# One DMA for x, and the first residual added by PE in the head output's bank

## The chip, the cores and the metric

The kernel runs on all 8 cores of one Trainium2 chip. Each core computes one of the 8 sequences of the batch (256 tokens of 256 features), with its own copy of all weights; nothing passes between cores. The metric is the device time of the slowest core in microseconds (us). Engines: PE (TensorE, matrix products and transposes into PSUM), DVE (VectorE), ACT (ScalarE), POOL (GpSimd, which cannot read PSUM), SP (issues loads and stores). A "bank" is one of the eight PSUM banks.

## The reference

```
x = x + attn_a(layernorm(x))   # attn_a: multi-query attention, 16 heads of 16, then an MLP
x = x + ffn(layernorm(x))      # gate and up with 8-bit weights, silu, down
x = x + attn_b(layernorm(x))   # one head of 256
x = x + ffn(layernorm(x))

attn_a(x):
    h = ln(x) * g1 + b1
    q = h @ wq + bq; k, v = split(h @ wkv + bkv)
    attn = causal_softmax(q k^T / 4) v
    x = attn @ wo + bo + x                       # the residual that this change moves
    h = ln(x) * g2 + b2
    return gelu(h @ wfc + bfc) @ wproj + bproj + x
```

All inputs are float32; the products split each operand into a high and a low part and add three products.

## The kernel before

Tokens are cut into two halves of 128, the index `i` of a step. A table, `ORDER` (line 53), lists the steps of the whole program; each engine's block walks the same list and issues its share of each step, in that order, strictly one after the other on its own queue. Semaphores tie the queues. The part that matters here is

```
    wo.0 bn2.0 wo.1 var2.0 bn2.1 var2.1 ln2.0 ln2.1 mqk.0 warm.4 tr2.0 wvo.0.0 tr2.1 wvo.0.1 warm.5
```

The steps of this stretch, for half i:
- `ts.i`: PE has transposed the attention's output; ACT rounds it (`ao_hi`, L554), DVE takes the rest (`ao_lo`, L760).
- `wo.i`: PE multiplies by `wo` into bank 3 (half 0) or 4 (half 1), six products at L897. DVE then adds `base[1]`, the normalised input plus the bias `bo`, into `cur[1]` (L813, shown as `wo_raw`, whose memory it uses).
- `bn2`, `var2`, `ln2`: DVE takes statistics of `cur[1]` (L705), aggregates them, adds epsilon (`veps`, L716); POOL raises to the power of −1/2 (`rstd`, L455); DVE normalises into `hn` (L721).
- `mqk`: PE multiplies two weight matrices of the later attention (`wqk`), four fp32 products of 256 columns into bank 3. It depends on no token, only on its bank. `wvo.0` does the like into bank 4.
- `warm.n`: products of zeros that keep PE occupied, of 512 columns each; `warm.4` has three.
- `tr2.i`: PE transposes `hn`; ACT and DVE scale and split it (`in_hi`, `in_lo`) for `fc.0`, the first feed-forward layer, after which `proj.0` multiplies by `wproj`.

Before PE fills a bank, `emptied` waits for the last reader of what the bank held; `last_read` names that reader's semaphore and count. For `wo` it is `cur_ok[1]`, the addition on DVE.

Preparation of weights is hung behind steps by tables. `ACT_PREP` lists chunks that ACT rounds (L510) and negates (L513): behind `ts.1` the four chunks of `wproj`. `POOL_PREP` lists accumulating DMAs, issued by POOL, that turn each negated half into the low part (L435, `wproj_lo`): the first half of `wproj` behind `raw.1`, so ahead of `var2.0` on POOL, the second behind `fc.0`. Each waits for two more negated chunks on ACT.

At the head SP issues two DMAs of 128 KB for `x`, one a half, then `wkv`, `wq` and the other loads. DVE takes statistics of half 0 (`bn1.0`), copies nine small selectors from the identity (`select`), and takes those of half 1 (`bn1.1`). ACT rounds `wkv` and `wq` when they land, and its next work is to scale the transposed halves (`tr1`, L533).

Of the kernel before, what the change touches and what calls it, by code (L numbers as in the profile page):

```python
# [15 lines left out]
ALU = mybir.AluOpType  # L16
# [13 lines left out]
HALVES = S // P  # L30
# [56 lines left out]


ACT_PREP = {"start": ["wkv0", "wq0"], "sm.1": ["wo0", "wfc0"], "raw.1": ["wfc1", "wfc2", "wfc3"],
            "ts.1": ["wproj0", "wproj1", "wproj2", "wproj3"]}  # L90

DVE_PREP = {"var1.1": ["wkv"], "sm.2": ["gate.m0", "gate.m1", "gate.g0"], "mt.2": ["gate.s0", "gate.g1", "gate.s1"],
# [17 lines left out]
def build(nc, x, columns, rows, wq, wkv, wo, wfc, wproj, w_qk_t, w_v, w_out_t, gate_w, up_w, down_w, out):  # L110
    ctx = ExitStack()
    with ctx:  # L112
# [3 lines left out]
        def sem(name):  # L116
            return ctx.enter_context(nc.semaphore(name))

        def halves(name):
            return [sem(f"{name}_{i}") for i in range(HALVES)]  # L120
# [94 lines left out]
        def bank(step, i, r=0):  # L215
            b = BANK[(step, i)]
            return banks[b[r] if isinstance(b, tuple) else b]
# [11 lines left out]
        grid8 = {n: sem(f"grid8_{n}") for n in shapes8}  # L229
        summed8 = {n: sem(f"summed8_{n}") for n in shapes8}  # L230
        rounded8 = {n: [sem(f"rounded8_{n}_{c}") for c in range(2)] for n in shapes8}
        x_loaded, stored = halves("x_loaded"), halves("stored")
        consts_step, consts_ok = sem("consts_step"), sem("consts_ok")
        zeros_ok, m_clear, sel_clear, ones_ok = sem("zeros_ok"), sem("m_clear"), sem("sel_clear"), sem("ones_ok")
        dve_step, base2_begun = sem("dve_step"), sem("base2_begun")
# [38 lines left out]
        def done(key, r=0):  # L274
            return pe_done[half_of(*key, r)], DONE_AT[(*key, r)] + 1
# [36 lines left out]
        def last_read(step, i, r):  # L312

            if step == "sm":
                return max_ok[i], r + 1
            if step == "st":
                return exped[i], r + 1
            if step == "mt":
                return m_ok[i], r + 1
            if step == "pv":  # L320
                return raw_ok[0 if i == 0 else 1], 1
            if step == "ta":
                return attn_ok[i], 1
            if step == "vp":
                return v_ok, 1
            if step == "k":
                return k_lo_ok, 1
            if step == "wvo":
                return (wvo_ok, bvo_ok)[r // 2], 1
            if step == "tw":  # L330
                return wqk_ok, r + 1
            if step == "mqk":
                return mqk_ok, 1
            if step == "cq":
                return cq_ok[i], 1
            if step == "q":
                return q_lo_ok, r + 1
            if step == "selk":
                return kst_ok, 1
            if step == "selq":  # L340
                return qst_ok, r + 1
            if step in AFFINE:
                return affine[i], int(step[2]) * (i + 1)
            if step in SPLITS:
                return split_lo(step, i, r)
            if step == "fc":
                return gelu, r + 1
            if step in FFN:
                return (silu_ok, fused)[r % 2], FFN[step] + r // 2 + 1
            if step == "sb":  # L350
                return sb_exp[i], 1
            if step in ("down", "dv"):
                return scaled_ok[r], 1 if step == "down" else 2
            if step == "proj":
                return cur_ok[2][r], 1
            return {"wo": cur_ok[1], "out": cur_ok[4]}[step][i], 1


        FILLS = [(s, i, r) for (s, i), parts in ITEMS if (s, i) in BANK for r in parts or range(parts_of(s, i))]
# [9 lines left out]
        def chunk(t, n, of=2):  # L369

            width = t.shape[1] * t.shape[2] // of
            return flat(t)[:, width * n:width * n + width]
# [4 lines left out]
        def tokens(i):  # L377
            return slice(P * i, P * i + P)
# [7 lines left out]
        @block.sync  # L386
        def _(sp):
            def load(name, dst, src):
                sp.dma_start(dst, src).then_inc(loaded[name], 16)

            def tiles(ap):
                return ap.rearrange("(k p) n -> p k n", p=P)

            for i in range(HALVES):
                sp.dma_start(x_in[:, i, :], x[0, tokens(i), :]).then_inc(x_loaded[i], 16)
            load("wkv", raw["wkv"][:, :, :], tiles(wkv))
            load("wq", raw["wq"][:, :, :], tiles(wq))
            load("columns", col_table[:, :], columns)
            load("rows", row_table[:, :], rows.partition_broadcast(P))
            for name, src in (("wo", wo), ("gate", gate_w), ("wfc", wfc), ("up", up_w), ("wproj", wproj),  # L400
                              ("down", down_w), ("wvb", w_v), ("wout", w_out_t), ("wqkb", w_qk_t)):
                load(name, raw[name][:, :, :], tiles(src))
            for i in range(HALVES):
                sp.wait_ge(final_ok[i], 1)
                sp.dma_start(out[0, tokens(i), :], final[:, i, :]).then_inc(stored[i], 16)
            for i in range(HALVES):
                sp.wait_ge(stored[i], 16)
# [96 lines left out]
        def _(act):  # L504
# [19 lines left out]
            for (step, i), parts in ITEMS:  # L524
# [63 lines left out]
                if key == ("nrm", 1):  # L588

                    for r in range(2):  # L590
                        act.wait_ge(*done(("tw", 0), r))
                        act.activation(chunk(wqk, r), bank("tw", 0, r)[:, :], ACT.Copy).then_inc(wqk_ok, 1)
                if step == "mqk":

                    act.wait_ge(*done(key))
                    act.activation(flat(w["mqk"][0]), bank(step, i)[:, :], ACT.Copy).then_inc(mqk_hi_ok, 1)
# [46 lines left out]
        def _(dve):  # L643
# [41 lines left out]
            def select():  # L685

                dve.wait_ge(sel_clear, 1)
                dve.wait_ge(consts_ok, 1)
                for slots_q, slots_k, part in (((0, 2), (0, 1), 0), ((1,), (2,), 1)):
                    for slot in slots_q:  # L690
                        dve.tensor_copy(sel_q[part][:, :, slot, :], blocks(ident[:, :], 4))
                    for slot in slots_k:
                        for odd in range(2):
                            ins = dve.tensor_copy(sel_k[part][:, odd, slot, HD * odd:HD * odd + HD], ident[0:HD, 0:HD])
                ins.then_inc(sel_ok, 1)

            for (step, i), parts in ITEMS:
                key = (step, i)
                if step in STATS:
                    n = STATS[step]  # L700
                    if n == 1:
                        dve.wait_ge(x_loaded[i], 16)
                    else:
                        dve.wait_ge(cur_ok[n - 1][i], 1)
                    dve.bn_stats(bnst[:, i, :], (x_in if n == 1 else cur[n - 1])[:, i, :]).then_inc(bn_ok[i], 1)  # L705
                if step in VARIANCE:
                    n = VARIANCE[step]
                    dve.wait_ge(bn_ok[i], n)
# [7 lines left out]
                    dve.tensor_scalar(veps[:, i, 0:1], mv[:, i, 1:2], EPS, None, ALU.add).then_inc(eps_ok[i], 1)  # L716
                if step in LN_NO:
                    n = LN_NO[step]
                    src = x_in if n == 1 else cur[n - 1]
                    dve.wait_ge(rstd_ok[i], 1 if n == 1 else n + 1)  # L720
                    dve.tensor_scalar(hn[:, i, :], src[:, i, :], mv[:, i, 0:1], rstd[:, i, (n == 1):(n == 1) + 1],  # L721
                                      ALU.subtract, ALU.mult).then_inc(normed[i], 1)
                if step in AFFINE and i == 1:

# [72 lines left out]
                if step == "nrm":  # L797
# [8 lines left out]
                                                dens[:, :, 2 * g:2 * g + 2].unsqueeze(3).broadcast_to([P, 4, 2, HD]),  # L806
                                                ALU.mult)
                    ins.then_inc(attn_ok[i], 1)
                if step in ("wo", "res2"):
                    n, done_by, r = {"wo": (1, key, 0), "res2": (2, ("proj", 0), i)}[step]  # L810
                    dve.wait_ge(*done(done_by, r))
                    dve.wait_ge(base_ok[n][i], 1)
                    dve.tensor_tensor(cur[n][:, i, :], bank(*done_by, r)[:, 0:H], base[n][:, i, :], ALU.add)\  # L813
                        .then_inc(cur_ok[n][i], 1)
                if step == "wvo" and parts == [1]:

                    dve.wait_ge(wvo_hi_ok, 1)
# [63 lines left out]
                if key == ("tr1", 1):  # L881

                    for j in range(HALVES):
                        dve.wait_ge(rstd_ok[j], 2)
                        dve.tensor_scalar(y[:, j, :], x_in[:, j, :], mv[:, j, 0:1], rstd[:, j, 0:1],
                                          ALU.subtract, ALU.mult).then_inc(y_ok[j], 1)
                if key == ("bn1", 0):
                    select()
                for name in DVE_PREP.get(f"{step}.{i}", []) if ends(step, i, parts) else []:
                    prepare(name)  # L890

# [2 lines left out]
        def _(pe):  # L894
# [16 lines left out]
            def rows_of(weight, o, i, hi, lo):  # L911

                return ([(o, hi[:, k, tokens(i)], wp[:, k, :]) for k in range(KT) for wp in weight],
                        [(o, lo[:, k, tokens(i)], weight[0][:, k, :]) for k in range(KT)])
# [28 lines left out]
            for (step, i), parts in ITEMS:  # L943
# [144 lines left out]
                if step == "wo":  # L1088
                    need("wo")
                    emptied(step, i)  # L1090
                    hi, lo = rows_of(w["wo"], bank(step, i)[:, 0:H], i, ao_hi, ao_lo)
                    pe.wait_ge(*split_hi("ts", i))
                    accumulate(hi, last=False)
                    pe.wait_ge(*split_lo("ts", i))
                    accumulate(lo, first=False).then_inc(pe_done[i], 1)
                if step == "wvo":
# [203 lines left out]
```

## Time and profile before

| | us |
|---|---|
| median of 3 runs (102.72 to 104.59) | 104.14 |
| the profiled execution | 102.5 |
| its span, slowest core | 100.8 |
| spans of the 8 cores | 98.0 to 100.8 |
| PE busy | 88.3 (88%) |
| DVE busy | 72.6 (72%) |
| ACT busy | 58.2 (58%) |
| POOL busy | 31.9 (32%) |

The time of an execution is a little more than the span from the first to the last instruction. Busy shares are means over the whole program; which wait ends last in a stretch is read from the stretch. The rows are of core 1, the slowest, where no other core is named.

### The profile page before, as it was taken

The page shows a single profiled execution, that of the slowest core. Times are in us where ns is not written, and L with a number is a line of the kernel's source. Part 1 is how long each engine was busy: PE and PEld are TensorE (multiplying, and loading weights), DVE is VectorE, ACT ScalarE, POOL GpSimd, SP SyncE. Part 2 cuts the span into 40 slices and gives each one's busy share as a digit, 9 for nine tenths or more (in the row PEclk, how much of TensorE's full clock was granted, in tenths as well). Part 3 has the DMA queues.
Part 4 walks back from the last instruction along what each step waited for, and adds up shares of the span by engine and source line. Part 5 has one row for each costly group of instructions (what it writes and reads, how often), then busy time and mean ns, then how long its engine had stood idle before and what let it go on. Part 6 is the DMA issues. An engine that isn't in the chain of part 4 may idle for free. (4 is left out here: it accounts for less than half of the span.)

```text
span 100.8 us, 1735 instructions; the slowest of 8 cores (98.0 to 100.8 us)
## 1 busy us (share of the span) xinstructions
PE 88.3 (88%) x574; PEld 67.7 (67%) x574; DVE 72.6 (72%) x186; ACT 58.2 (58%) x123; POOL 31.9 (32%) x55
## 2 busy tenths in 40 slices
PE   5929998998699698999599999999989989999960
PEld 2215886765235466789499597999728957489950
DVE  5577537999998568499997854388674788738861
ACT  5245395789798999849960012468513357148700
POOL 6349820427662466156310250000043400400000
PEclk9995899999999999999999998599999999999998
DMA  4699999999849699953992008000000000000003
GB/s 65 136 304 235 318 334 272 349 302 262 254 89 184 133 200 204 211 98 76 196 191 56 0 10 156 0 0 0 0 0 0 7 0 0 3 0 0 7 0 104
DMA packets 6729, 11.98 MB, mean 119 GB/s; under 512 B 832, under 2 KB 4160, under 8 KB 6720
## 3 DMA queue, kind: packets, MB, share of 16 engines
q0 software_dynamic: 1584, 4.72, 24.4%
q1 hardware_dynamic: 5136, 7.15, 23.8%
q8 instruction: 5, 0.08, 0.3%
q14 instruction: 4, 0.03, 0.1%
HBM read 6.88 MB, written 0.26 MB: 71 GB/s over the span
## 5 line engine op out<-in xcount | busy, mean ns | idle before, releaser
L950 PE MATMUL bank<-zeros_b 128*128 128x512 bf16 x60 | 17.7, 427 | 2.1 <-DVE zeros_b L680 1.1
L455 POOL TENSOR_TENSOR rstd<-veps,neg_half 128x1 f32<-128x1 f32 x10 | 6.0, 617 | 30.1 <-DVE veps L716 30.1
L950 PEld LDWEIGHTS bank<-zeros_b 128*128 128x128 bf16 x60 | 6.0, 106 | 8.4 <-issue 2.6
L554 ACT ACTIVATE in_hi<-bank 128x256 fp32r<-128x256 f32 x6 | 2.3, 384 | 15.5 <-PE bank L972 15.5
L844 DVE SCALAR_TENSOR_TENSOR wfc_raw<-bank,columns,wproj_raw 128x256 f32<-128x256 f32 x12 | 5.8, 483 | 4.5 <-ACT wproj_raw L629 2.8
L629 ACT ACTIVATE wproj_raw<-bank,columns 128x256 f32<-128x256 f32 x12 | 5.7, 475 | 5.2 <-PE bank L897 4.9
L796 DVE TENSOR_REDUCE m<-bank 128x2 f32<-128x512 f32 (+1 forms) x12 | 7.5, 683 | 1.1 <-PE bank L1034 1.0
L586 ACT ACTIVATE probs<-bank 128x512 f32<-128x512 f32 x12 | 6.5, 599 | 1.1 <-PE bank L1060 0.9
L1060 PE MATMUL bank<-qst,kst 128*128 128x512 f32 x12 | 4.7, 459 | 1.4 <-DVE qst L776 1.0
L972 PE MATMUL bank<-ident,hn 128*128 128x128 f32 x16 | 3.4, 297 | 2.9 <-DVE hn L721 2.9
L496 POOL TENSOR_SCALAR_AFFINE_SELECT probs<-probs 128x512 f32<-128x512 f32 x6 | 4.4, 752 | 3.9 <-ACT probs L586 3.9
L972 PEld LDWEIGHTS bank<-ident,hn 128*128 128x128 f32 x16 | 1.7, 146 | 5.8 <-DVE hn L721 3.4
L897 PE MATMUL bank<-in_hi,gate_8bit 128*128 128x256 f32 x24 | 5.4, 309 | 0.0
L897 PE MATMUL bank<-in_lo,gate_8bit 128*128 128x256 f32 x24 | 5.4, 310 | 0.0
L897 PE MATMUL bank<-down_8bit,mid_hi 128*128 128x256 f32 x24 | 5.3, 280 | 0.0
L633 ACT ACTIVATE mid_hi<-wfc_raw 128x256 fp32r<-128x256 f32 x12 | 4.9, 411 | 0.6 <-DVE wfc_raw L844 0.6
L897 PE MATMUL bank<-down_8bit,qst 128*128 128x256 f32 x24 | 5.2, 279 | 0.0
L897 PE MATMUL bank<-wproj_hi,mid_hi 128*128 128x256 f32 x16 | 4.1, 286 | 1.2 <-DMA wproj_lo<-wproj_raw 1.2
L849 DVE TENSOR_TENSOR qst<-wfc_raw,mid_hi 128x256 fp32r<-128x256 f32 x12 | 5.0, 417 | 0.3 <-ACT mid_hi L633 0.3
L897 PE MATMUL bank<-in_lo,up_8bit 128*128 128x256 f32 x24 | 5.2, 302 | 0.0
L623 ACT ACT_TABLE_LOAD x4 | 5.1, 1283 | 0.1
L897 PE MATMUL bank<-in_hi,up_8bit 128*128 128x256 f32 x24 | 5.1, 298 | 0.0
(220 smaller groups left out, 267.3 us busy)
## 6 DMA issues: line engine op xcount, KB each, us to landing
wfc_raw<-in_wfc SPq DMA_DIRECT2D x1, 1024.0 KB, 12.6
wproj_raw<-in_wproj SPq DMA_DIRECT2D x1, 1024.0 KB, 15.9
wfc_lo<-wfc_raw POOLq DMA_DIRECT2D x2, 512.0 KB, 4.8
wproj_lo<-wproj_raw POOLq DMA_DIRECT2D x2, 512.0 KB, 5.6
gate_raw<-in_gate_w SPq DMA_DIRECT2D x1, 768.0 KB, 9.0
up_raw<-in_up_w SPq DMA_DIRECT2D x1, 768.0 KB, 13.9
down_raw<-in_down_w SPq DMA_DIRECT2D x1, 768.0 KB, 17.2
gate_raw<-grid POOLq DMA_DIRECT2D x2, 384.0 KB, 4.4
```

Of the source, the lines that this page charges most:

```text
L455: pool.tensor_tensor(rstd[:, i, c:c + 1], veps[:, i, c:c + 1], neg_half[:, :], ALU.pow)\
L586: act.activation(probs[i][:, r, :], bank(step, i, r)[:, :], ACT.Exp, scale=HD ** -0.5)\
L623: act.activation(scratch[:, :], ident[:, 0:1], NEXT_TABLE[key])
L629: act.activation(silu[:, S * t:S * t + S], bank(step, i, 2 * t)[:, 0:S], ACT.Silu, scale=col["gate_scale"][:, t:t + 1]).then_inc(silu_ok, 1)
L633: act.activation(mid_hi[:, t - 1, :], full[:, S * t - S:S * t], ACT.Copy).then_inc(fuse_hi, 1)
L796: dve.reduce_max(dst, src, axis=AX_X).then_inc(max_ok[i], 1)
L844: dve.scalar_tensor_tensor(out=full[:, f], in0=bank(step, i, 2 * t + 1)[:, 0:S], scalar=col["up_scale"][:, t:t + 1], in1=silu[:, f], op0=A ...
L849: dve.tensor_tensor(mid_lo[:, t - 1, :], full[:, S * t - S:S * t], mid_hi[:, t - 1, :].bitcast(F32), ALU.subtract).then_inc(fuse_lo, 1)
L897: ins = pe.matmul(o, sta, mov, start=(first and n == 0), stop=(last and n == len(products) - 1))
L950: pe.matmul(bank(step, i)[:, :], zeros_b[:, :], zeros_b[:, :].unsqueeze(1).broadcast_to([P, 4, P]), start=True, stop=True)
L972: ins = pe.transpose(bank(step, i)[:, P * k:P * k + P], src[:, P * k:P * k + P], ident[:, :])
L1060: ins = pe.matmul(b[:, :], keys, qst[:, 4 * g:4 * g + 4, tokens(min(i, 1))], start=True, stop=not masked)
```

## The change

The change does five things.
1. `x` comes by one DMA of 256 KB, with one semaphore; both statistics wait for all of it. DVE's selector copies go ahead of `bn1.0`.
2. In `wo.i` PE first multiplies `base[1]` by the identity into the bank, one fp32 product of 256 columns, and accumulates the six products on top. DVE's addition is gone.
3. `bn2` and `ln2` read the bank. ACT copies the bank to `cur[1]` after `bn2` of that half; `ln2` waits for the copy.
4. The bank counts as empty when `ln2` of its half is done (`normed` at 2).
5. ACT prepares chunks 2 and 3 of `wproj` behind `tr2.1` instead of `ts.1`.

```
 ACT_PREP = {...
-            "ts.1": ["wproj0", "wproj1", "wproj2", "wproj3"]}
+            "ts.1": ["wproj0", "wproj1"], "tr2.1": ["wproj2", "wproj3"]}
...                                                           # last_read
-            return {"wo": cur_ok[1], "out": cur_ok[4]}[step][i], 1
+            if step == "wo":
+                return normed[i], 2
+            return cur_ok[4][i], 1
...                                                           # SP
-            for i in range(HALVES):
-                sp.dma_start(x_in[:, i, :], x[0, tokens(i), :]).then_inc(x_loaded[i], 16)
+            sp.dma_start(x_in[:, :, :], tiles(x[0, :, :])).then_inc(x_loaded, 16)
...                                                           # ACT
+                if step == "wo":
+                    act.wait_ge(bn_ok[i], 2)
+                    act.activation(cur[1][:, i, :], bank(step, i)[:, 0:H], ACT.Copy).then_inc(cur_ok[1][i], 1)
...                                                           # DVE
+            select()
...
-                        dve.wait_ge(x_loaded[i], 16)
+                        dve.wait_ge(x_loaded, 16)
+                        src = x_in[:, i, :]
+                    elif n == 2:
+                        dve.wait_ge(*done(("wo", i)))
+                        src = bank("wo", i)[:, 0:H]
...
-                    src = x_in if n == 1 else cur[n - 1]
+                    src = x_in[:, i, :] if n == 1 else bank("wo", i)[:, 0:H] if n == 2 else cur[n - 1][:, i, :]
                     dve.wait_ge(rstd_ok[i], 1 if n == 1 else n + 1)
+                    if n == 2:
+                        dve.wait_ge(cur_ok[1][i], 1)
...
-                if step in ("wo", "res2"):
-                    n, done_by, r = {"wo": (1, key, 0), "res2": (2, ("proj", 0), i)}[step]
-                    dve.wait_ge(*done(done_by, r))
-                    dve.wait_ge(base_ok[n][i], 1)
-                    dve.tensor_tensor(cur[n][:, i, :], bank(*done_by, r)[:, 0:H], base[n][:, i, :], ALU.add)\
-                        .then_inc(cur_ok[n][i], 1)
+                if step == "res2":                            # as before, for res2 alone
...
-                if key == ("bn1", 0):
-                    select()
...                                                           # PE, step wo
+                    pe.wait_ge(base_ok[1][i], 1)
+                    accumulate([(bank(step, i)[:, 0:H], ident[:, :], base[1][:, i, :])], last=False)
                     pe.wait_ge(*split_hi("ts", i))
-                    accumulate(hi, last=False)
+                    accumulate(hi, first=False, last=False)
```

On PE, from the last products of `wo.1` to `tr2.1` (`wqk` is mqk, `zeros_b` warm.4, `ident,hn` the transposes tr2, `wout_raw,wvb_raw` wvo), before:

```order
L897 MATMUL bank4<-wo_hi,ao_lo 128x256 [waits lo_made_1]
L897 MATMUL bank4<-wo_hi,ao_lo 128x256
L897 MATMUL bank3<-wqk 128x256 [waits wqk_ok,cur1_ok_0]
L897 MATMUL bank3<-wqk 128x256 x3
L950 MATMUL bank0<-zeros_b 128x512 x3
L972 MATMUL bank7<-ident,hn 128x128 [waits raw_ok_1,normed_0]
L972 MATMUL bank7<-ident,hn 128x128
L897 MATMUL bank4<-wout_raw,wvb_raw 128x256 [waits cur1_ok_1,loaded_wout,loaded_wvb]
L897 MATMUL bank4<-wout_raw,wvb_raw 128x256
L967 MATMUL bank5<-ident,hn 128x128 [waits lo_made_0,normed_1]
```

and with the change (the base product, `base1,ident`, stands five rows ahead, before the first product of `wo.1`):

```order
L908 MATMUL bank4<-wo_hi,ao_lo 128x256 [waits lo_made_1]
L908 MATMUL bank4<-wo_hi,ao_lo 128x256
L908 MATMUL bank3<-wqk 128x256 [waits wqk_ok,normed_0]
L908 MATMUL bank3<-wqk 128x256 x3
L961 MATMUL bank0<-zeros_b 128x512 x3
L983 MATMUL bank7<-ident,hn 128x128 [waits raw_ok_1,normed_0]
L983 MATMUL bank7<-ident,hn 128x128
L908 MATMUL bank4<-wout_raw,wvb_raw 128x256 [waits normed_1,loaded_wout,loaded_wvb]
L908 MATMUL bank4<-wout_raw,wvb_raw 128x256
L978 MATMUL bank5<-ident,hn 128x128 [waits lo_made_0,normed_1]
```

The order on PE stands but for the base products; mqk and wvo now wait for `normed` of half 0 and 1 where they waited for the addition.

On POOL, unchanged by the change, the stretch from the last DMAs of the attention to the second half of `wproj`:

```order
L446 DMA up_raw<-probs0 128x768 [waits summed8_up]
L435 DMA wproj_lo<-wproj_raw 128x1024 [waits w_neg_ok_wproj]
L455 TENSOR_TENSOR rstd<-veps,neg_half 128x1 [waits eps_ok_0]
L455 TENSOR_TENSOR rstd<-veps,neg_half 128x1 [waits eps_ok_1]
L478 TENSOR_TENSOR base2<-base2,wo_raw 128x256 [waits base2_begun,cur1_ok_0,lo_made_1,lo_made_0]
L478 TENSOR_TENSOR base2<-base2,wo_raw 128x256 [waits cur1_ok_1,base2_begun]
L435 DMA wproj_lo<-wproj_raw 128x1024 [waits w_neg_ok_wproj]
```

Nothing moved here; what the two `rstd` wait for (`veps`, by `eps_ok`) and what the last DMA waits for (ACT's negated chunks) are made at other times.

## Rows read from the trace of the kernel before

**Rows 1.** Spans and mean granted clock of three cores.

```profile
core 1: 100.8 us, clock 0.961
...
core 3: 98.9 us, clock 1.000
core 4: 98.0 us, clock 1.000
```

**Rows 2.** Who waited for whom, 36 to 51 us: total, times, longest.

```profile
POOL base L478 <- DVE in_lo L735: 3.2, 1, 3.2
...
PE bank L897 <- DMA wproj_lo<-wproj_raw: 1.2, 1, 1.2
```

**Rows 3.** Timeline, 36 to 51 us: start, us, engine, line, what [idle before <-releaser].

```profile
36.77 0.40 PE L897 MATMUL bank<-wo_hi,ao_lo 128*128 128x256 f32 x2
36.78 1.02 DVE L678 TENSOR_SCALAR gate_8bit<-gate_raw 128x768 fp32r<-128x768 f32 x2
...
37.48 0.40 PE L897 MATMUL bank<-wo_hi,ao_lo 128*128 128x256 f32 x2
37.72 0.42 DVE L813 TENSOR_TENSOR wo_raw<-bank,base 128x256 f32<-128x256 f32 x1
37.78 0.65 ACT L513 ACTIVATE wproj_lo<-wproj_raw 128x512 fp32r<-128x512 f32 x1
...
38.19 1.99 PE L897 MATMUL bank<-wqk 128*128 128x256 f32 x8 [0.32 <-DVE wo_raw L813]
...
38.72 0.85 POOL L435 DMA_DIRECT2D wproj_lo<-wproj_raw  x1 [1.85 <-ACT wproj_lo L513]
...
39.04 0.15 DVE L716 TENSOR_SCALAR veps<-mv 128x1 f32<-128x1 f32 x1
...
39.30 1.38 POOL L455 TENSOR_TENSOR rstd<-veps,neg_half 128x1 f32<-128x1 f32 x2
...
40.02 0.81 PE L950 MATMUL bank<-zeros_b 128*128 128x512 bf16 x3
40.19 0.93 DVE L721 TENSOR_SCALAR hn<-wo_raw,mv,rstd 128x256 f32<-128x256 f32 x2 [0.26 <-POOL rstd L455]
...
40.67 0.43 PE L972 MATMUL bank<-ident,hn 128*128 128x128 f32 x2
...
42.11 0.41 DVE L729 TENSOR_SCALAR in_full<-bank,columns 128x128 f32<-128x128 f32 x1 [0.99 <-PE bank L967]
...
43.09 0.60 ACT L600 ACTIVATE wvo_hi<-bank 128x512 fp32r<-128x512 f32 x1
...
44.85 0.84 ACT L615 ACTIVATE wfc_raw<-bank,columns 128x256 f32<-128x256 f32 x2 [1.16 <-PE bank L897]
...
45.61 0.89 POOL L435 DMA_DIRECT2D wproj_lo<-wproj_raw  x1
...
50.30 0.35 PE L897 MATMUL bank<-wproj_hi,mid_hi 128*128 128x256 f32 x1 [1.24 <-DMA wproj_lo<-wproj_raw]
```

**Rows 4.** The tile rstd, whole span and 36 to 44 us: ns min/median/max.

```profile
L455 POOL TENSOR_TENSOR rstd<-veps,neg_half x10: 545/558/863, 5.8 to 86.5; 128x1 f32<-128x1 f32 x10
...
L455 POOL TENSOR_TENSOR rstd<-veps,neg_half x2: 661/762/863, 39.3 to 40.0; 128x1 f32<-128x1 f32 x2
```

**Rows 5.** Timeline of the head, 0 to 20 us.

```profile
0.81 0.86 SPq L395 DMA_DIRECT2D x_in<-in_x  x2
...
4.97 0.43 DVE L705 BATCH_NORM_STATS2 bnst<-x_in 128x6 f32<-128x256 f32 x1 [0.72 <-DMA x_in<-in_x]
...
6.69 0.63 ACT L510 ACTIVATE mid_hi<-wq_raw 128x512 fp32r<-128x512 f32 x1 [1.25 <-DMA wq_raw<-in_wq]
...
6.89 0.41 PE L972 MATMUL bank<-ident,hn 128*128 128x128 f32 x2 [1.96 <-DVE hn L721]
```

**Rows 6.** Two stretches: length, busy by engine, granted clock, DMA share, GB/s.

```profile
8.00:10.00 2.00, 2.00 (x8) 1.12 (x7) 1.55 (x5) 0.86 (x3) 2.00 (x3) 0.50 0.90 238
...
62.00:64.00 2.00, 2.00 (x12) 2.00 (x12) 1.15 (x5) 0.47 (x1) 0.00 (x0) 0.56 0.26 48
```

More of the change, by code:

```diff
@@ L231, in build @@
         rounded8 = {n: [sem(f"rounded8_{n}_{c}") for c in range(2)] for n in shapes8}
-        x_loaded, stored = halves("x_loaded"), halves("stored")
+        x_loaded, stored = sem("x_loaded"), halves("stored")
         consts_step, consts_ok = sem("consts_step"), sem("consts_ok")
@@ L701, in _ @@
                     if n == 1:
-                        dve.wait_ge(x_loaded[i], 16)
+                        dve.wait_ge(x_loaded, 16)
[3 more added lines that the diff above has]
+                        src = bank("wo", i)[:, 0:H]
                     else:
                         dve.wait_ge(cur_ok[n - 1][i], 1)
-                    dve.bn_stats(bnst[:, i, :], (x_in if n == 1 else cur[n - 1])[:, i, :]).then_inc(bn_ok[i], 1)
+                        src = cur[n - 1][:, i, :]
+                    dve.bn_stats(bnst[:, i, :], src).then_inc(bn_ok[i], 1)
                 if step in VARIANCE:
@@ L718, in _ @@
                     n = LN_NO[step]
-                    src = x_in if n == 1 else cur[n - 1]
+                    src = x_in[:, i, :] if n == 1 else bank("wo", i)[:, 0:H] if n == 2 else cur[n - 1][:, i, :]
                     dve.wait_ge(rstd_ok[i], 1 if n == 1 else n + 1)
-                    dve.tensor_scalar(hn[:, i, :], src[:, i, :], mv[:, i, 0:1], rstd[:, i, (n == 1):(n == 1) + 1],
+                    if n == 2:
+                        dve.wait_ge(cur_ok[1][i], 1)
+                    dve.tensor_scalar(hn[:, i, :], src, mv[:, i, 0:1], rstd[:, i, (n == 1):(n == 1) + 1],
                                       ALU.subtract, ALU.mult).then_inc(normed[i], 1)
@@ L808, in _ @@
                     ins.then_inc(attn_ok[i], 1)
-                if step in ("wo", "res2"):
-                    n, done_by, r = {"wo": (1, key, 0), "res2": (2, ("proj", 0), i)}[step]
-                    dve.wait_ge(*done(done_by, r))
-                    dve.wait_ge(base_ok[n][i], 1)
-                    dve.tensor_tensor(cur[n][:, i, :], bank(*done_by, r)[:, 0:H], base[n][:, i, :], ALU.add)\
-                        .then_inc(cur_ok[n][i], 1)
+                if step == "res2":
+                    dve.wait_ge(*done(("proj", 0), i))
+                    dve.wait_ge(base_ok[2][i], 1)
+                    dve.tensor_tensor(cur[2][:, i, :], bank("proj", 0, i)[:, 0:H], base[2][:, i, :], ALU.add)\
+                        .then_inc(cur_ok[2][i], 1)
                 if step == "wvo" and parts == [1]:
```

## The prediction

> **What bounds the kernel now.** I read the cores first. The slowest of the eight, core 1, spans 100.8 us at a mean granted clock of 0.961; cores 3 and 4 keep 1.000 and need 98.9 and 98.0 [rows 1]. The profiled execution took 102.5 us, 1.7 around the span, and lies 1.64 below the 104.14 median of three runs.
>
> Then the waits of the middle. From the head output to the first feed-forward layer no load from memory ends a wait; engines wait for each other. The only DMA that ends one is wproj_lo, for which PE stands 1.2 us ahead of proj, and its issue sits on POOL behind L478, which waits 3.2 us for in_lo of the tr2 split [rows 2]. So proj is tied to tr2: what delays tr2 delays that DMA and everything behind it, and nothing there absorbs a shift.
>
> Last the timeline of that stretch on core 1 [rows 3]. The reader is to see what PE does while DVE and POOL normalise. It ends wo.1 at 37.48 + 0.40 = 37.88, then computes mqk (38.19 to 40.18) and the warm products (from 40.02) inside the normalisation, which takes until hn at 40.19. tr2.0 starts at 40.67. mqk costs nothing today because its bank, 3, is free after one DVE addition (37.72 + 0.42).
>
> **The change, part by part.**
>
> *mqk moves onto the path.* Bank 3 is wo.0's. It now counts as empty when normed reaches 2, when hn of half 0 has been written, not when the addition is done. mqk stands ahead of warm.4 and tr2.0 on PE, so its wait holds both, wvo and tr2.1 too, although tr2.0 waits for no more than that same hn. mqk's four fp32 products take 40.02 − 38.19 = 1.83 us from start to next start, the three warm products 40.67 − 40.02 = 0.65 [rows 3]. Where tr2.0 starts now, mqk will, so tr2.0 comes 1.83 + 0.65 = 2.48 later if hn is on time.
>
> *When hn of half 0 comes.* DVE is free at 37.72, after gate_8bit. wo.0 ends at 36.77 + 0.40 = 37.17 now; the base product in front, of the form of the four mqk products, costs 1.83 / 4 = 0.46, so 37.63, and bn2.0 starts at 37.72 where the addition stood. The two additions leave DVE, and veps of half 0, now at 39.04 + 0.15 = 39.19, is ready about 38.6 (an estimate: bn_stats 0.43, then the two small steps). That looks like a gain of 0.6, but POOL does not take it. Ahead of rstd POOL has the wproj_lo DMA, whose wait for ACT's second negated chunk (37.78 + 0.65 = 38.43) is unchanged: it starts at 38.72 and takes 0.85, to 39.57. rstd of half 0 is entered at 39.30 but lasts 863 ns where the median is 558 [rows 4]; 39.57 + 0.56 = 40.13 is its end within 0.03. So the DMA issue holds rstd now, will hold it again, and hn still starts at 40.19. Gain: 0. If POOL were free, the gain would reach 0.8 (rstd from about 38.75 instead of 39.57).
>
> *Reads from PSUM.* No row shows hn or bn_stats from PSUM. hn takes 0.41 for 256 columns from SBUF; the nearest scaling from PSUM, L729, takes 0.41 for 128 [rows 3]. Below: no cost. Above: 0.13, if 128 more columns come on top of L729, at half the 0.26 that 256 columns add to a one-column step of 0.15 such as veps (an estimate). A gain is excluded, since L729 is not shorter with half the columns. I take 0.07, the middle. By the Trainium skill (VectorE: DVE Perf Modes, section on the TRN2 errata) a DVE step with a PSUM source pays 120 fixed cycles against 58 from SBUF, 0.065 us at its 0.96 GHz; by that the sum would be the same to 0.01, a cost that speaks against reading the bank.
>
> *The second half.* Two base products put wo.1's end at 37.88 + 0.92 = 38.80; bn2.1 then starts before 39, still ahead of rstd of half 1, which follows half 0 on POOL. Price 0, hidden by POOL; without that cover 0.46. The same holds for wvo.0.0, whose bank 4 now waits for hn of half 1: PE reaches it only after mqk.
>
> *ACT.* Each copy of the bank to SBUF follows its bn_stats and must end before that half's hn: about 38.5 and 39.7 against 40.19 and later, price 0. Two wproj chunks leave ts.1, which makes that room, for the place behind tr2.1. Their four steps (0.65 each, issued every 0.52) now begin where wvo_hi stands, 43.09 plus the shift, and end 2.2 later. The first gelu, 44.85 plus the shift, comes about 0.9 late. Cover: PE cannot start proj before 50.30 plus the shift, since it waits for wproj_lo [rows 2, 3], and the late gelu is ready 3 us before that. The fourth negated chunk, on which that DMA's issue waits too, ends at about 45.3 plus the shift, and POOL saw the last such chunk 0.29 later: 45.6 against 45.61. That cover is nearly zero, and when it goes the cost is at most some 0.3. I count 0.
>
> *The head.* SP issues x twice in 0.86 us; one issue fewer puts wkv, wq and all later loads about 0.43 earlier. On core 1 two chains meet on ACT: the second half of x lands for bn1.1 at 4.97 and ends in tr1 (6.89 + some 0.4), and wq lands at 6.69 and its rounding ends at 7.32, ahead of the tr1 scalings on that queue [rows 5]. Only a gain of both counts. Best end: −0.43, the whole issue step. Worst end: +0.43, if all of x lands when the second half does now and both bn_stats (0.43) follow. The selector copies, moved ahead of bn1.0, fill the time in which DVE waits for x (0.72 idle today): 0. All bytes still pass the same queues, so I take −0.2, half the better end.
>
> **Sum:** 1.83 + 0.65 + 0.07 − 0.2 = +2.35 us. Against the execution's own 102.5 that is 104.85; on the median, 104.14 + 2.35 = **106.5**, or 2.3% slower.
>
> **The rivals.**
> - *POOL lets rstd through.* If the 0.58 between the DMA's start and rstd's is all that POOL loses and the long rstd has another reason, hn comes up to 0.8 earlier. For: rstd's row begins at 39.30, 0.11 after veps. Against: its 863 ns [rows 4]. Time: 106.5 − 0.8 = 105.7, within 2%; it decides as soon as hn is 0.3 earlier.
> - *The clock falls in the new gap.* PE will stand still from 38.80 to about 40.74. On core 1 a pause of 1.96 ahead of tr1 was followed by a granted clock of 0.50 over 8 to 10 us [rows 5, 6]. That clock and the 0.56 of 62 to 64 cost core 1, against cores 3 and 4, 1.9 to 2.8 together, some 1.2 for one. Against: PE is dense just before and after the gap. Time: 107.7. The Trainium skill (TensorE: Matmul & The Clock Gate, section on HAM oscillation) has the same mechanism: waits that leave PE idle throw it back to the half clock, so the next piece starts cold. The head of core 1 agrees.
> - *The clock stays up, and the kernel is not slower.* If the later phase of the work spares the slowest core both stretches at half clock [rows 6], it gets back 1.9 to 2.8, say 2.35, and the time is 104.1. For: cores 3 and 4 ran that program at 1.000 [rows 1]. Against: one core of eight is enough to spoil it, and nothing ahead of 62 us changes but its phase. It decides only if both stretches show 1.00 on every core.
> - *One DMA is no earlier.* x waits for its last byte, both halves start late: +0.43 in place of −0.2, 107.1.
>
> **How the numbers follow.** Forecast 0.52, POOL lets rstd through 0.18, clock falls 0.17, clock stays up 0.06, x no earlier 0.07. The predicted time is the forecast's. Range: the forecast's own is 105.9 to 107.0 (PSUM 0 to 0.13, head −0.43 to +0.2). For 8 in 10 it goes down past the 105.7 of the first rival to 104.3, since three runs of one program lay 1.9 apart with their median near the top, and up past the 107.7 of the second to 108.3. Two per cent (2.1 us, about what a measurement of this kernel tells from no change) lies at 106.2, inside the forecast: I give slower 0.61 (two thirds of the forecast, nearly all of the second and fourth rivals, some of the first), no change 0.36, faster 0.03.
>
> **What would show it.** mqk starting within 0.1 of hn's end, 2.5 us ahead of tr2.0; rstd of half 0 ending near 40.15 on a core whose wo.0 starts as now, though veps is 0.6 earlier; the same gap from tr2.1 to the end as now; proj still waiting for wproj_lo. Wrong would be: mqk before hn, rstd near 39.4, a proj that starts less than 2 us later against wo.0 than now, or a wq that lands where it did.

## The result, and the profile after

The changed kernel takes 106.88 us in the median of 4 runs (106.27 to 108.15). The kernel before, run beside it on the same chip, takes 104.25 (102.72 to 104.59). The ratio of the runs that can be compared is **1.0388, interval 1.0336 to 1.0440**: some 4 us, or 3.9%, slower. (The median of before holds runs in which the cores of one die were slowed; the ratio leaves such runs out, which is why it is larger than the quotient of the medians.) The profiled execution takes 106.27 us against 102.5, which is 3.8 more, and its slowest core spans 104.6 us against the 100.8 of [rows 1].

The cores of the changed kernel, span and mean granted clock:

```profile
core 1: 104.6 us, clock 0.967
...
core 3: 104.3 us, clock 0.967
core 4: 101.8 us, clock 0.976
core 5: 102.6 us, clock 0.983
```

Core 1 is the slowest again. Its timeline from the last warm products ahead of `wo.0` to `proj` answers to [rows 3] (start, us, engine, line of the changed kernel, what, idle before and its releaser; `base,ident` is the new base product, L735 is hn, L743 the split of tr2, L620 the first gelu):

```profile
34.93 0.82 PE L961 MATMUL bank<-zeros_b 128*128 128x512 bf16 x3 [0.99 <-ACT wqk L593]
...
35.59 0.59 PE L908 MATMUL bank<-base,ident 128*128 128x256 f32 x2
...
37.27 0.42 DVE L717 BATCH_NORM_STATS2 bnst<-bank 128x6 f32<-128x256 f32 x1
37.63 0.39 PE L908 MATMUL bank<-wo_hi,ao_lo 128*128 128x256 f32 x2
...
37.95 0.15 DVE L728 TENSOR_SCALAR veps<-mv 128x1 f32<-128x1 f32 x1
38.28 0.85 POOL L436 DMA_DIRECT2D wproj_lo<-wproj_raw  x1 [1.86 <-ACT wproj_lo L514]
...
38.85 1.38 POOL L456 TENSOR_TENSOR rstd<-veps,neg_half 128x1 f32<-128x1 f32 x2
39.75 1.06 DVE L735 TENSOR_SCALAR hn<-bank,mv,rstd 128x256 f32<-128x256 f32 x2 [0.85 <-POOL rstd L456]
40.35 3.68 PE L908 MATMUL bank<-wqk 128*128 128x256 f32 x8 [2.33 <-DVE hn L735]
43.82 0.86 PE L961 MATMUL bank<-zeros_b 128*128 128x512 bf16 x3
...
44.51 0.38 PE L983 MATMUL bank<-ident,hn 128*128 128x128 f32 x2
...
46.95 0.36 PE L908 MATMUL bank<-in_hi,wfc_hi 128*128 128x256 f32 x1
...
49.24 0.83 ACT L620 ACTIVATE wfc_raw<-bank,columns 128x256 f32<-128x256 f32 x2
49.41 0.90 POOL L436 DMA_DIRECT2D wproj_lo<-wproj_raw  x1
54.10 0.36 PE L908 MATMUL bank<-wproj_hi,mid_hi 128*128 128x256 f32 x1 [1.24 <-DMA wproj_lo<-wproj_raw]
```

mqk now waits 2.33 us for hn. Two things cost time in it. It has moved behind the normalisation, and there it takes 3.68 us where the kernel before needs 1.99 [rows 3]. Core 4 shows the first without the second:

```profile
34.11 0.82 PE L961 MATMUL bank<-zeros_b 128*128 128x512 bf16 x3 [0.99 <-ACT wqk L593]
...
39.53 1.99 PE L908 MATMUL bank<-wqk 128*128 128x256 f32 x8 [2.33 <-DVE hn L735]
41.36 0.81 PE L961 MATMUL bank<-zeros_b 128*128 128x512 bf16 x3
42.01 0.38 PE L983 MATMUL bank<-ident,hn 128*128 128x128 f32 x2
...
44.44 0.36 PE L908 MATMUL bank<-in_hi,wfc_hi 128*128 128x256 f32 x1
```

The granted clock tells the two apart. The stretches of 40 to 44 us on core 1, and then the same two on core 4 (length, busy by engine, clock, DMA share, GB/s):

```profile
40.00:42.00 2.00, 1.65 (x4) 1.39 (x5) 0.81 (x2) 0.00 (x0) 0.23 (x1) 0.62 1.09 207
42.00:44.00 2.00, 2.00 (x6) 1.33 (x6) 0.00 (x0) 0.00 (x0) 0.00 (x0) 0.52 0.80 158
```

```profile
40.00:42.00 2.00, 2.00 (x11) 1.43 (x10) 0.00 (x0) 0.44 (x1) 0.00 (x0) 1.00 1.09 211
42.00:44.00 2.00, 2.00 (x13) 1.76 (x12) 0.41 (x1) 1.45 (x5) 0.00 (x0) 1.00 0.45 88
```

Core 1 runs mqk near half clock (0.52: the 1.2 GHz level), core 4 at full clock. mqk takes 3.28, 3.68, 3.15, 3.67 and 3.63 us on cores 0, 1, 3, 6 and 7, and 1.99 on cores 2, 4 and 5.

For the account I measure from the start of the warm products ahead of `wo.0` to the first product of `fc.0`. Before, on core 1, these rows hold its ends:

```profile
35.37 0.82 PE L950 MATMUL bank<-zeros_b 128*128 128x512 bf16 x3 [0.99 <-ACT wqk L592]
...
43.15 0.36 PE L897 MATMUL bank<-in_hi,wfc_hi 128*128 128x256 f32 x1
```

That is 7.78 us before, 10.33 after on core 4 (+2.55), 12.02 after on core 1 (+4.24). The other 1.69 is the clock: mqk lasts 3.47 from start to next start instead of 1.83, and the warm products 0.69 instead of 0.65. It is the same on all five cores with half clock, 1.64 to 1.69: where mqk takes less, the warm products behind it take more, as on core 3:

```profile
40.35 3.15 PE L908 MATMUL bank<-wqk 128*128 128x256 f32 x8 [2.33 <-DVE hn L735]
43.29 1.38 PE L961 MATMUL bank<-zeros_b 128*128 128x512 bf16 x3
```

The rest of core 1 hardly moves: it reaches the stretch 0.44 us earlier, and from `fc.0` to the end it needs 57.65 us in both kernels. 4.24 − 0.44 = 3.80 is the difference of the spans. The 0.44 is core 1's own: its clock was 0.50 over 8 to 10 us before [rows 6] and 1.00 after. On the mean of the eight cores the stretch begins at 34.69 after and at 34.73 before.

### The profile page after: what moved, and what is told of

Same layout as the page of the kernel before. It is cut to its first block and busy times, and to the rows that moved or that the text cites. A ratio compares the mean times of both kernels' runs of the same rounds, so it can differ in the third digit from the quotient of the medians.

```text
span 104.6 us, 1742 instructions; the slowest of 8 cores (101.8 to 104.6 us)
## 1 busy us (share of the span) xinstructions
PE 90.8 (87%) x578; PEld 69.1 (66%) x578; DVE 72.5 (69%) x184; ACT 58.6 (56%) x125; POOL 31.7 (30%) x55
## 3 DMA queue, kind: packets, MB, share of 16 engines
q1 hardware_dynamic: 5120, 7.15, 23.4%
## 5 line engine op out<-in xcount | busy, mean ns | idle before, releaser
L961 PE MATMUL bank<-zeros_b 128*128 128x512 bf16 x60 | 19.0, 452 | 2.1 <-DVE zeros_b L685 1.1
L908 PE MATMUL bank<-wqk 128*128 128x256 f32 x8 | 3.7, 641 | 2.3 <-DVE hn L735 2.3
```

Source lines behind the costliest of these rows:

```text
L908: ins = pe.matmul(o, sta, mov, start=(first and n == 0), stop=(last and n == len(products) - 1))
L961: pe.matmul(bank(step, i)[:, :], zeros_b[:, :], zeros_b[:, :].unsqueeze(1).broadcast_to([P, 4, P]), start=True, stop=True)
```

## The experiments

The first four kernels were timed beside the kernel before in one session (102.69 us median), the last three in another (102.47). **Theory:** bank 3 counting as empty only behind hn makes the whole loss, in two parts that add up: mqk and warm.4 on the path, and the half clock behind the pause. POOL's queue, which holds hn as it did before, keeps the earlier statistics from shortening the wait. **Rivals:** the reads from PSUM, the base products or the moved wproj chunks carry it, or the DMA of x.

**1. mqk in another bank.** The changed kernel with one number altered:

```diff
-("mqk", 0): 3
+("mqk", 0): 2
```

> The change, with mqk written to bank 2 instead of bank 3; bank 2 is free since the split of ts.1, so mqk no longer waits for hn of half 0. Theory (mqk's wait puts 2.5 us on the path and, by the pause of PE that it makes, the clock's fall of up to 1.7 more): mqk starts within 0.3 us of wo.1's end, takes 1.99 on every core, tr2.0 follows hn of half 0 by under 0.1, and the first fc product comes 7.9 us after warm.3 starts (7.78 before, 10.3 to 12.0 with the change); time 0 to 0.3 us above the kernel before, ratio 0.995 to 1.008. Rival (PSUM reads, ACT's later wproj chunks or the base products carry a good part of the loss): ratio 1.01 to 1.03, with fc to proj longer than 7.15.

Measured: ratio 1.0023, 0.9981 to 1.0065. On core 1:

```profile
36.88 1.89 PE L908 MATMUL bank<-wqk 128*128 128x256 f32 x8
...
39.37 0.44 PE L983 MATMUL bank<-ident,hn 128*128 128x128 f32 x2
39.98 1.10 PE L908 MATMUL bank<-wout_raw,wvb_raw 128*128 128x256 f32 x4 [0.17 <-DVE hn L735]
40.91 0.38 PE L978 MATMUL bank<-ident,hn 128*128 128x128 f32 x2
```

mqk follows `wo.1` without a wait, and the loss is gone. Everything else of the change is still there; all of it together costs at most 0.7 us by the interval. What is left shows in the stretch, which takes 8.32 us where 7.9 was expected, 0.54 more than before: hn reads PSUM (below), and wvo.0.0, whose bank 4 now waits for hn of half 1, sits between the two transposes 1.54 us apart instead of 1.13. In the changed kernel mqk hid that second wait.

**2. The pause filled.** The changed kernel with ten products of zeros ahead of mqk:

```diff
-mqk.0 warm.4 tr2.0
+warm.14 mqk.0 warm.4 tr2.0          # warm.14: 10 products, bank 0
```

> The change, with ten more warm products on PE ahead of mqk, which fill its pause of 2.3 us between wo.1 and hn of half 0; mqk still waits. Theory (the wait costs 2.5 us everywhere, and the pause lets the clock fall on most cores, which doubles part of mqk): mqk takes 1.99 on all cores instead of up to 3.7, granted clock 1.00 between 40 and 44 us, warm.3 to fc 10.3 on all cores; ratio to before 1.022 to 1.028 instead of 1.039. Rival (the fall has nothing to do with the pause): mqk still takes 3.3 to 3.7 on several cores, ratio 1.035 or more.

Measured: ratio 1.0132, 1.0088 to 1.0175, below what was expected. On core 5, the slowest, and then the clock there on core 1:

```profile
38.38 2.33 PE L961 MATMUL bank<-zeros_b 128*128 128x512 bf16 x10
40.86 1.99 PE L908 MATMUL bank<-wqk 128*128 128x256 f32 x8 [0.16 <-DVE hn L735]
```

```profile
40.00:42.00 2.00, 1.85 (x9) 1.25 (x7) 1.06 (x2) 0.00 (x0) 0.51 (x1) 1.00 1.06 201
42.00:44.00 2.00, 2.00 (x12) 1.45 (x11) 0.00 (x0) 1.08 (x3) 0.00 (x0) 1.00 0.93 182
```

mqk starts as late as with the change but takes 1.99 us on all eight cores, and the stretch is 10.33 on the slowest: exactly the change without its half clock. So the pause of PE, not the late start, brings the half clock. By the ratios the filling gives back 1.0388 − 1.0132 = 0.0256, or 2.6 us, give or take 0.7 by the two intervals; the stretch gives back 1.69. Cores that keep a clock of 1.000 throughout span 101.1 and 101.2 us here, 98.0 to 98.9 before, which is about the +2.55; but the slowest core, which decides, has a mean clock of 0.977 to 0.984 in all 4 runs compared, where before it is at 0.959 to 0.966 in 10 of 19. So slowest cores that lose the clock twice may have become rarer elsewhere in the program. With 4 runs that is a reading, not shown, and why it should be so no kernel here tested.

**3. Only the DMA of x.** The kernel before with one 256 KB DMA and the selector copies ahead of bn1.0:

```diff
-for i in range(HALVES):
-    sp.dma_start(x_in[:, i, :], x[0, tokens(i), :]).then_inc(x_loaded[i], 16)
+sp.dma_start(x_in[:, :, :], tiles(x[0, :, :])).then_inc(x_loaded, 16)
```

> The kernel before, with only x as one DMA of 256 KB and the selector copies ahead of bn1.0. Theory (the head ends with wq on ACT and POOL, and wq lands no earlier): statistics of x start at 4.16 on nearly all cores, tr1 at 6.4, wq's rounding as before at 5.9 to 7.4, the first k product at 8.3 to 9.7 as before; ratio 0.995 to 1.005. Rival (one issue fewer counts, as the prediction had it): wq 0.2 to 0.4 earlier, ratio 0.994 to 0.998. Rival (waiting for all of x costs): ratio 1.003 or more.

Measured: ratio 0.9980, 0.9944 to 1.0015. The head is worth nothing that these runs can see. The rows of the changed kernel say why. Core 1, 1 to 8 us:

```profile
1.80 0.46 SPq L391 DMA_DIRECT2D wq_raw<-in_wq  x1
...
4.01 0.23 DVE L699 CAST sel_k_lo<-ident 16x16 fp32r<-16x16 f32 x2
4.17 0.74 DVE L717 BATCH_NORM_STATS2 bnst<-x_in 128x6 f32<-128x256 f32 x2
...
7.22 0.63 ACT L511 ACTIVATE mid_hi<-wq_raw 128x512 fp32r<-128x512 f32 x1 [3.17 <-DMA wq_raw<-in_wq]
```

Both halves of x are there by the time the selector copies end, and tr1 starts at 6.40 instead of 6.89. wq is issued 0.39 earlier than before, at 1.80, yet is rounded 0.53 later than in [rows 5]; over the eight cores its rounding starts at 6.89 on average, before at 6.65. So an earlier issue did not bring an earlier landing; what does set the landing no run here separates. The k product comes behind it, at 9.19 on average against 9.07.

**4. POOL freed.** The changed kernel with the first wproj_lo DMA hung behind `var2.1`, so behind both rstd:

```diff
-"raw.1": ["wfc0", "wfc1", "up.b0", "wproj0"],
+"raw.1": ["wfc0", "wfc1", "up.b0"], "var2.1": ["wproj0"],
```

> The change, with POOL's first wproj_lo DMA moved behind var2.1, so that rstd of both halves goes ahead of it; mqk still waits for hn. Theory (that DMA's issue holds rstd of half 0, and so hn, by nearly a microsecond): rstd of half 0 starts 0.1 after veps and takes 0.56 instead of 0.86, hn comes 3.9 us after warm.3 starts instead of 4.82, and with it mqk and tr2.0; time 0.9 us below the change, up to 2 if the shorter pause spares the clock: ratio to before 1.018 to 1.03. Rival (the DMA does not hold rstd, its long duration has another reason): hn stays at 4.8, ratio stays at 1.035 to 1.04.

Measured: ratio 1.0087, 1.0036 to 1.0139, below what was expected. On core 3, POOL, PE and DVE:

```profile
37.87 0.56 POOL L456 TENSOR_TENSOR rstd<-veps,neg_half 128x1 f32<-128x1 f32 x1 [1.76 <-DVE veps L728]
38.66 0.55 POOL L456 TENSOR_TENSOR rstd<-veps,neg_half 128x1 f32<-128x1 f32 x1 [0.23 <-DVE veps L728]
39.16 0.88 POOL L436 DMA_DIRECT2D wproj_lo<-wproj_raw  x1
```

```profile
34.61 0.82 PE L961 MATMUL bank<-zeros_b 128*128 128x512 bf16 x3 [0.99 <-ACT wqk L593]
...
39.11 1.99 PE L908 MATMUL bank<-wqk 128*128 128x256 f32 x8 [1.40 <-DVE hn L735]
```

```profile
38.51 0.55 DVE L735 TENSOR_SCALAR hn<-bank,mv,rstd 128x256 f32<-128x256 f32 x1
```

rstd takes 0.56 us, and hn starts 3.90 us after the warm products instead of 4.82: the DMA issue had held it for 0.92. The pause of PE shrinks from 2.33 to 1.40 us, and behind it mqk takes 1.99 on all eight cores. By the ratios this kernel wins 0.0301, or 3.1 us, over the change, give or take 0.7: 0.92 is POOL's hold and up to 1.69 the clock that no longer falls here. The 0.5 that is left lies within the intervals.

**5. Only the wait.** The kernel before with the one edit that lets the bank count as empty later; no base product, no read from PSUM:

```diff
-            return {"wo": cur_ok[1], "out": cur_ok[4]}[step][i], 1
+            if step == "wo":
+                return normed[i], 2
+            return cur_ok[4][i], 1
```

> The kernel before, with one edit: bank 3 (and bank 4) counts as empty when hn of its half is done, not when the addition is. Theory: this wait alone makes the loss. mqk starts behind hn of half 0, some 5.3 us after warm.3 instead of 2.8; warm.3 to fc.0 grows from 7.78 by 1.83 + 0.65 = 2.5 to about 10.3 on cores at full clock; PE stands still for some 2.7 us ahead of mqk, and the granted clock falls on several cores between 40 and 44 us, as with the change; ratio 1.03 to 1.045. Rival: the rest of the change (reads of PSUM, base products, wproj chunks) carries part of the loss: then ratio below 1.025. Rival: no clock fall without the base products ahead of the gap: about 1.025 or, as in the kernel whose gap was filled with products of zeros, 1.013.

Measured: 106.4 and 107.84 us in the two runs that can be compared, against 102.47 for the kernel before; that is too few for an interval, but both lie above every run of before in that session (101.39 to 103.93). mqk on core 1:

```profile
39.50 3.07 PE L899 MATMUL bank<-wqk 128*128 128x256 f32 x8 [2.79 <-DVE hn L723]
```

PE pauses 2.8 us. Of cores 0 to 3, mqk takes 3.07 to 3.59 on cores 1, 2 and 3, and 1.99 on core 0. The stretch takes 10.21 us on core 0 and 11.80 to 11.88 on the other three: 2.43 and 4.0 to 4.1 more than before, where the whole change makes 2.55 and 4.24. So this one edit brings the loss by itself, in a kernel that has none of the other parts of the change; that the time grows by as much rests on two runs.

**6 and 7. POOL freed and warm.4 left out**, once in the changed kernel with mqk in bank 2 (the edits of 1 and 4), once in the kernel before (the edit of 4):

```diff
-mqk.0 warm.4 tr2.0
+mqk.0 tr2.0
```

> The changed kernel with mqk in bank 2, the first wproj_lo DMA behind var2.1 on POOL, and warm.4 left out. Theory: with the wait gone and POOL free the normalisation ends earlier and PE can use it: hn of half 0 starts 3.9 us after warm.3 (4.8 with POOL held), tr2.0 4.7 after it (5.3 before, 5.4 with bank 2 alone), fc.0 7.4 to 7.5 after it (7.78 before, 8.32 with bank 2 alone); ratio 0.995 to 0.999. Rival: without warm.4 the granted clock falls in this stretch: fc.0 over 8 us after warm.3, ratio 1.005 to 1.015. Rival: the later DMA makes proj late: fc.0 to proj over 7.15.

> The kernel before, with the first wproj_lo DMA behind var2.1 on POOL, and warm.4 left out. Theory: POOL's hold and warm.4 end together in the kernel before, so both have to go to win anything: rstd of half 0 takes 0.56 instead of 0.86, hn starts 4.5 us after warm.3 instead of 4.8, tr2.0 5.0 instead of 5.3, fc.0 7.4 to 7.5 instead of 7.78; ratio 0.995 to 1.0. Rival: veps, not POOL, sets hn: fc.0 7.7 or more after warm.3, ratio 1.0. If this kernel is as fast as the changed one with the same two edits, the additions by PE are worth nothing in themselves.

Measured: 0.9989 (0.9960 to 1.0018) for the changed kernel so mended, 0.9988 (0.9952 to 1.0024) for the kernel before. The first on core 7, the second on core 3:

```profile
35.03 0.82 PE L961 MATMUL bank<-zeros_b 128*128 128x512 bf16 x3 [0.99 <-ACT wqk L593]
...
39.69 0.38 PE L983 MATMUL bank<-ident,hn 128*128 128x128 f32 x2
40.36 1.10 PE L908 MATMUL bank<-wout_raw,wvb_raw 128*128 128x256 f32 x4 [0.29 <-DVE hn L735]
...
42.65 0.36 PE L908 MATMUL bank<-in_hi,wfc_hi 128*128 128x256 f32 x1
```

```profile
35.27 0.82 PE L950 MATMUL bank<-zeros_b 128*128 128x512 bf16 x3 [0.99 <-ACT wqk L592]
...
40.24 0.44 PE L972 MATMUL bank<-ident,hn 128*128 128x128 f32 x2 [0.16 <-DVE hn L721]
...
42.73 0.36 PE L897 MATMUL bank<-in_hi,wfc_hi 128*128 128x256 f32 x1
```

The stretch takes 7.62 and 7.46 us instead of 7.78. The first is 0.1 to 0.2 longer than expected, because wvo.0.0 waits 0.29 for its bank ahead of the second transpose. Neither gain can be told from none in the time of the whole kernel, and the two kernels are alike within their intervals: the addition by PE and what came with it, freed of the wait, neither win nor lose measurably here. No version tried beats the kernel before by a measurable amount.

## Why the prediction came out as it did, point by point

- **mqk on the path** (1.83 + 0.65): on core 4 mqk to the next start is 41.36 − 39.53 = 1.83, the warm products 0.65, and mqk starts 0.06 after hn of half 0 ends (39.75 + 0.54 on core 1). Experiments 1 and 5 show the wait to be necessary and, by itself, sufficient.
- **hn no earlier.** veps of half 0 is ready 3.17 us after the warm products' start, 0.65 earlier than before, and hn still starts at 4.82, as before (40.19 − 35.37). Experiment 4 measures the hold at 0.92; the prediction had put it at 0.8. The rival that POOL lets rstd through is out.
- **PSUM, 0.07.** The term was about half of what it should have been, since it took the middle of its bounds. A whole tile's row, hn from the bank in the changed kernel:

```profile
L735 DVE TENSOR_SCALAR hn<-bank,mv,rstd x2: 544/544/544, 39.8 to 40.3; 128x256 f32<-128x256 f32 x2
```

  It takes 544 ns, from SBUF 414: 0.13 more, the upper bound. That bound was L729's 0.41 for 128 columns from PSUM [rows 3] plus 0.13 for 128 columns more, and 0.54 is what came. By the fixed cycles that the Trainium skill names (VectorE: DVE Perf Modes, section on the TRN2 errata) the difference would be 0.065, an estimate; the measurement decides, and it is twice that. bn_stats, on the other hand, takes 0.43 from the bank and 0.42 from SBUF, as means of its two halves: no such cost. That the stretch on core 4 grows by 2.55, the predicted 1.83 + 0.65 + 0.07, owes 0.05 to a shorter step between the transposes (1.08 instead of 1.13).
- **Base products.** Priced at 0.46 each; from the first product of `wo.0` to the end of `wo.1` PE needs 38.02 − 35.59 = 2.43 us, before 1.66, so they cost 0.39 each, and 0.2 of that lies where PE used to wait for ao_hi. Hidden behind POOL in the changed kernel, as forecast. But as wo.1 ends sooner than the sum had it, the pause is 2.33 us and not the 1.94 that the prediction counted (38.80 to 40.74).
- **ACT.** Both copies end by 38.90, ahead of hn. The first gelu comes 2.29 us after `fc.0` starts, before 1.70: 0.6 late, not 0.9, and covered. `fc.0` to `proj` is 7.15 in both, and `proj` still waits 1.24 for wproj_lo. Price 0.
- **The head, −0.2.** This step failed: the gain is 0. It let an issue that starts earlier count as a landing that is earlier; wq's landing did not follow its issue (experiment 3). That is the last of the signs of being wrong that the prediction named.
- **The clock.** This is where the size went. The forecast's sum has no term for it: the prediction took the pause of PE to be harmless there and gave a fall of the clock 0.17, because PE is dense before and after. It fell on five of eight cores, and the time of the kernel is that of the slowest. The price that the rival named, some 1.2 us, was too small as well: each of the five cores loses 1.64 to 1.69 in the stretch. So the account is 1.83 + 0.65 + 0.07 for the wait, 1.7 for the clock, nothing for the head. The prediction's reason for caution could have been weighed better. [rows 5, 6] showed a pause of 1.96 us followed by half clock, as long as the 1.94 that was to come. In the same trace every pause of PE between 1.2 and 1.65 us, on any of the eight cores, left the clock at 1.00, so the one pause of that length was the one to go by. And with eight cores even a modest chance on each makes a fall on one of them likely. The mechanism of the Trainium skill named there (TensorE: Matmul & The Clock Gate, section on HAM oscillation) agrees with the trace on five cores: behind the wait of 2.33 us the next piece runs at 0.52 to 0.62 on core 1. Behind the same wait it runs at 1.00 on cores 2, 4 and 5.
- **The median.** That 106.5 lies so near 106.88 is luck. The 104.14 that the sum was put on is such a median as the result's first paragraph describes, 1.4 above the 102.72 of its fastest run, and the sum was 1.45 too small: on the profiled executions it said +2.35 and the trace says +3.8. The two errors cancel. The rival's sum, +3.55, was the nearer one.

## What to carry to other kernels

Freeing a bank later is a wait on whoever uses that bank next, even if that user has nothing to do with the data; look there before counting the operation that was saved, and move the next user to a free bank. When a wait leaves TensorE idle, price the clock as well as the wait, and price it for the slowest of all the cores. A step that becomes ready earlier gains nothing if its consumer's queue is held by something else, here a DMA issue on POOL; read the next engine's queue before booking the gain.

## What the runs showed of the hardware that was not expected

- The same pause has different effects on cores that run the same program. It is 2.32 to 2.33 us on every core of the changed kernel, and the clock of mqk fell on five and stayed at 1.00 on three; why these, no run shows. Behind the 1.40 us of experiment 4 and the 0.15 of experiment 2 it fell on none of eight. A pause is not the only way: on core 1 before, the clock of 0.56 over 62 to 64 us [rows 6] comes with PE busy for 7.8 of the 8 us ahead of it. Nor is the length all: a pause of 2.03 us in the head of experiment 2 (core 5, up to 10.16 us) left the clock at 1.00.
- A read from PSUM costs DVE 0.13 us more in the scaling of hn and under 0.01 in bn_stats, over the same 128x256 block.
- One DMA of 256 KB brought both halves of x before 4.2 us on most cores, where the second of two came as late as 4.97 [rows 5]; the load issued behind it landed no earlier.
